# A chunked delta-rule layer and a top-1 expert layer on eight cores: when GpSimd issues the gathers and scatters of the expert stage

### Which function is being tuned?

```python
def ffn(x, Wr, br, We1, be1, We2, be2):          # x: (8, 2048, 1024), 4 experts, F = 4096
    logits = jnp.einsum('blh,he->ble', x, Wr) + br
    top_expert = jnp.argmax(logits, axis=-1)
    mask = jax.nn.one_hot(top_expert, 4, dtype=x.dtype)
    out = jnp.zeros_like(x)
    for e in range(4):
        h1 = jax.nn.relu(jnp.einsum('blh,hf->blf', x, We1[e]) + be1[e])
        oe = jnp.einsum('blf,fh->blh', h1, We2[e]) + be2[e]
        out = out + mask[..., e:e + 1] * oe
    return out

# attn: gated delta-rule recurrence over chunks, 8 heads of 128 (not touched by the change)
x = x + attn(layernorm(x), W_write, W_gate, W_out, W_beta, W_alpha, dt_bias, A_log)
x = x + ffn(layernorm(x), Wr, br, We1, be1, We2, be2)
```

### Which lines change?

The helpers that issued four gathers or two scatters in one go are split into single ones. Before, at the start of block b, GpSimd issued four gathers for block b + 1, then the first weight gather, then both scatters of block b - 1. Now the gathers for block b + 2 are issued within the second layer of block b, one behind the weight gathers 0, 2, 5 and 7; the two scatters stand before the weight gathers 0 and 1 of the next block's first layer, each behind a wait for two more groups of TensorE. The waits that protect the token slot and the bias tiles move along: the slot of block b + 2 is that of block b - 1, whose scatters are issued in the same block b. The first two blocks' gathers are issued ahead of the loop, but for one bias.

```diff
--- before.py
+++ after.py
@@ -417,31 +417,45 @@
     eng.drain()
     eng.wait_ge(k.sem.s_idx, 1)
     last_token, last_weight, last_bias = eng.to_reg(2047), eng.to_reg(4095), eng.to_reg(511)
-    gather_tokens(nc, eng, k, dr, 0, last_token, last_bias)
+    for u in range(2):
+        gather_rows(nc, eng, k, dr, 0, u, last_token)
+    gather_bias1(nc, eng, k, dr, 0, last_bias)
+    gather_bias2(nc, eng, k, dr, 0, last_bias)
+    for u in range(2):
+        gather_rows(nc, eng, k, dr, 1, u, last_token)
+    gather_bias1(nc, eng, k, dr, 1, last_bias)
     for b in range(NB):
-        if b + 1 < NB:
-            if b >= 2:
-
-                eng.wait_ge(d_y(k, (b + 1) % 3), 32 * ((b - 2) // 3 + 1))
-            eng.wait_ge(k.sem.s_be2, b + 1)
-            if b >= 1:
-                eng.wait_ge(k.sem.s_relu, 32 * b)
-            gather_tokens(nc, eng, k, dr, b + 1, last_token, last_bias)
         for c in range(8):
+            if b > 0 and c < 2:
+                eng.wait_ge(k.sem.s_h1, 32 * b + 4 * c + 2)
+                eng.wait_ge(k.sem.s_y, 4 * b)
+                scatter_rows(nc, eng, k, out_d, b - 1, c, last_token)
+            if b == 0 and c == 2:
+                eng.wait_ge(k.sem.s_be2, 1)
+                gather_bias2(nc, eng, k, dr, 1, last_bias)
             if b + 1 < NB:
                 eng.wait_ge(k.sem.s_h1, 32 * b + 4 * c + 4)
                 nc.gpsimd.indirect_dma_start(out=k.w1f(c), out_offset=None, in_=dr["we1t"][:], in_offset=rows_at(k.widx_u[:, b + 1, c:c + 1]),
                                              bounds_check=last_weight, oob_is_err=False).then_inc(d_w1(k, c), 16)
-            if c == 0 and b > 0:
-                eng.wait_ge(k.sem.s_y, 4 * b)
-                scatter_tokens(nc, eng, k, out_d, b - 1, last_token)
         for c in range(8):
             if b + 1 < NB:
                 eng.wait_ge(k.sem.s_g2f, 8 * b + c + 1)
                 nc.gpsimd.indirect_dma_start(out=k.w2f(c), out_offset=None, in_=dr["we2t"][:], in_offset=rows_at(k.widx_u[:, b + 1, c:c + 1]),
                                              bounds_check=last_weight, oob_is_err=False).then_inc(d_w2(k, c), 16)
+            if b + 2 < NB:
+                if c in (0, 2):
+                    if b >= 1:
+                        eng.wait_ge(d_y(k, (b + 2) % 3), 32 * ((b - 1) // 3 + 1))
+                    gather_rows(nc, eng, k, dr, b + 2, c // 2, last_token)
+                if c == 5:
+                    eng.wait_ge(k.sem.s_relu, 32 * b + 32)
+                    gather_bias1(nc, eng, k, dr, b + 2, last_bias)
+                if c == 7:
+                    eng.wait_ge(k.sem.s_be2, b + 2)
+                    gather_bias2(nc, eng, k, dr, b + 2, last_bias)
     eng.wait_ge(k.sem.s_y, 4 * NB)
-    scatter_tokens(nc, eng, k, out_d, NB - 1, last_token)
+    for u in range(2):
+        scatter_rows(nc, eng, k, out_d, NB - 1, u, last_token)
     for slot in range(3):
         eng.wait_ge(d_y(k, slot), 32 * ((NB + 2 - slot) // 3))
 
@@ -502,22 +516,26 @@
     nc.gpsimd.memset(k.xs, 0.0).then_inc(k.sem.s_dw, 1)
 
 
-def gather_tokens(nc, eng, k, dr, b, last_token, last_bias):
-    for u in range(2):
-        nc.gpsimd.indirect_dma_start(out=k.x2g(b % 3, u), out_offset=None, in_=dr["x2d"][:],
-                                     in_offset=rows_at(k.slot_u[:, 2 * b + u:2 * b + u + 1]),
-                                     bounds_check=last_token, oob_is_err=False).then_inc(d_xg(k, b % 3), 16)
+def gather_rows(nc, eng, k, dr, b, u, last_token):
+    nc.gpsimd.indirect_dma_start(out=k.x2g(b % 3, u), out_offset=None, in_=dr["x2d"][:],
+                                 in_offset=rows_at(k.slot_u[:, 2 * b + u:2 * b + u + 1]),
+                                 bounds_check=last_token, oob_is_err=False).then_inc(d_xg(k, b % 3), 16)
+
+
+def gather_bias1(nc, eng, k, dr, b, last_bias):
     nc.gpsimd.indirect_dma_start(out=k.be1g(b % 2), out_offset=None, in_=dr["be1t"][:], in_offset=rows_at(k.bidx_u[:, b:b + 1]),
                                  bounds_check=last_bias, oob_is_err=False).then_inc(d_be1(k, b % 2), 16)
+
+
+def gather_bias2(nc, eng, k, dr, b, last_bias):
     nc.gpsimd.indirect_dma_start(out=k.be2g, out_offset=None, in_=dr["be2t"][:], in_offset=rows_at(k.bidx_u[:, b:b + 1]),
                                  bounds_check=last_bias, oob_is_err=False).then_inc(k.sem.d_be2, 16)
 
 
-def scatter_tokens(nc, eng, k, out_d, b, last_token):
-    for u in range(2):
-        nc.gpsimd.indirect_dma_start(out=out_d[:], out_offset=rows_at(k.slot_u[:, 2 * b + u:2 * b + u + 1]),
-                                     in_=k.x2g(b % 3, u, 0, 1024), in_offset=None,
-                                     bounds_check=last_token, oob_is_err=False).then_inc(d_y(k, b % 3), 16)
+def scatter_rows(nc, eng, k, out_d, b, u, last_token):
+    nc.gpsimd.indirect_dma_start(out=out_d[:], out_offset=rows_at(k.slot_u[:, 2 * b + u:2 * b + u + 1]),
+                                 in_=k.x2g(b % 3, u, 0, 1024), in_offset=None,
+                                 bounds_check=last_token, oob_is_err=False).then_inc(d_y(k, b % 3), 16)
 
 
 def prog_tensor(nc, eng, k):
```

### Where does the old version spend its time?

One profiled execution on the slowest core, in us unless ns is written; L12 is line 12 of the kernel. 1 busy time (PEld: TensorE's weight loads), 2 busy tenths in 40 slices (PEclk: granted clock), 3 DMA queues, 4 the chain that ended last, 5 costly groups with the idle time before them and its releaser, 6 DMA issues.

```text
span 1356.2 us, 22811 instructions; the slowest of 8 cores (1320.0 to 1356.2 us)
## 1 busy us (share of the span) xinstructions
PE 1061.2 (78%) x8188; PEld 708.7 (52%) x8188; DVE 431.8 (32%) x956; ACT 472.0 (35%) x940; POOL 421.0 (31%) x482
## 2 busy tenths in 40 slices
PE   1536567678877887852999898989898989898995
PEld 1424345455554555531756475656566665657572
DVE  6675746575566545542010101010100101010100
ACT  2226253466555565410404131313222231314130
POOL 3142332228223433003342423242323232324200
PEclk9966877897799888965998999989898989898998
DMA  5641567663980110184710399849976993101000
GB/s 129 125 76 38 75 78 119 88 92 69 118 110 33 48 48 33 48 249 147 227 34 19 67 197 197 165 114 186 191 160 142 195 216 99 48 1 48 1 2 0
DMA packets 49802, 136.65 MB, mean 101 GB/s; under 512 B 23152, under 2 KB 24096, under 8 KB 41504
## 3 DMA queue, kind: packets, MB, share of 16 engines
q0 software_dynamic: 39616, 94.29, 39.7%
q1 hardware_dynamic: 10080, 40.91, 10.4%
HBM read 427.84 MB, written 36.72 MB: 343 GB/s over the span
## 4 chain that ended last, share of the span: by engine, by line
PE 65%; DVE 10%; ACT 10%; issue 8%; DMA 2%; DVEq 2%; POOL 1%; ACTq 1%; POOLq 0%; SPq 0%
PE pq L911 26%; PE pq L927 22%; PE pq L786 5%; ACT arena L1576 3%; DMA x2d<-arena 2%; PE pq L880 2%; ACT arena L1580 2%; DVE arena L1059 1%; DVE arena L1209 1%; ACT arena L1551 1%; DVE arena L1259 1%; PE pq L940 1%; DVE arena L1221 1%; PE pq L731 1%; DVE arena L1201 1%
## 5 line engine op out<-in xcount | busy, mean ns | idle before, releaser
L911 PE MATMUL pq<-arena 128*128 128x256 bf16 x2816 | 341.1, 286 | 48.3 <-ACT arena L1501 32.3
L911 PEld LDWEIGHTS pq<-arena 128*128 128x128 bf16 x2816 | 287.1, 103 | 102.8 <-issue 55.6
L1501 ACT ACTIVATE arena<-pq,arena 128x256 bf16<-128x256 f32 x352 | 164.7, 474 | 470.4 <-PE pq L911 467.3
L927 PE MATMUL pq<-arena 128*128 128x512 bf16 x1408 | 309.0, 379 | 0.0
L927 PEld LDWEIGHTS pq<-arena 128*128 128x128 bf16 x1408 | 136.9, 98 | 159.1
L1404 DVE COPY arena<-pq 128x1024 bf16<-128x1024 bf16 x22 | 15.2, 692 | 531.9 <-PE pq L940 531.9
L433 POOL DMA_INDIRECT arena<-we1t,widx_u x80 | 79.8, 997 | 204.9 <-PE pq L911 198.4
L441 POOL DMA_INDIRECT arena<-we2t,widx_u x80 | 79.1, 989 | 205.7 <-PE pq L927 200.2
L467 POOL TENSOR_TENSOR arena<-arena 128x1024 bf16<-128x1024 bf16 x16 | 31.6, 1977 | 252.6 <-PE pq L719 236.6
L786 PE MATMUL pq<-arena 128*128 128x512 bf16 x256 | 76.2, 452 | 0.1
L731 PE MATMUL pq<-arena 128*128 128x512 bf16 x256 | 68.0, 426 | 0.0
(11 more groups left out here) (220 smaller groups left out, 1430.3 us busy)
## 6 DMA issues: line engine op xcount, KB each, us to landing
arena<-x SPq DMA_DIRECT2D x29, 512.0 KB, 4.6
x2d<-arena SPq DMA_DIRECT2D x16, 513.0 KB, 8.1
w1b<-we1t POOLq DMA_DIRECT2D x16, 512.0 KB, 16.6
w2b<-we2t POOLq DMA_DIRECT2D x16, 512.0 KB, 23.3
arena<-w1b SPq DMA_DIRECT2D x8, 1024.0 KB, 19.6
arena<-w2b SPq DMA_DIRECT2D x8, 1024.0 KB, 18.1
arena<-wwT POOLq DMA_DIRECT2D x1, 2048.0 KB, 20.5
arena<-woT POOLq DMA_DIRECT2D x1, 2048.0 KB, 18.0
```

The costliest lines, as they stand in the source:

```text
L911: mm = nc.tensor.matmul(pk[i % 3][:, 0:256], k.w1(c)[:, kc, fi * 128:(fi + 1) * 128], k.xhT(b % 2)[:, kc, :], start=(kc == 0), stop=(kc == ...
L927: mm = nc.tensor.matmul(pk[4 + u * 2 + jh][:, 0:512], k.h1(c * 4 + fs)[:, u * 128:(u + 1) * 128], k.w2(c)[:, fs, jh * 512:(jh + 1) * 512], ...
L1501: s.activation(k.h1(f), k.pk[(b * 32 + f) % 3][:, 0:256], AF.Relu, bias=k.be1g(b % 2)[:, f:f + 1]).then_inc(k.sem.s_relu, 1)
```

### How long did it take before?

| what | value |
|---|---|
| time, median of 3 runs | 1348.67 us (1344.48 to 1349.51) |
| profiled execution: its own time | 1358.05 us |
| profiled execution: span of the slowest core (core 7) | 1356.2 us |
| spans of the 8 cores | 1320.0 to 1356.2 us |
| PE busy | 1061.2 us (78%) |
| POOL busy | 421.0 us (31%), 482 instructions |
| L911 PE, first layer | x2816, 341.1 us |
| L927 PE, second layer | x1408, 309.0 us |
| expert stage on core 7, first L911 to last L927 | 640.3 to 1340.0 us |

### What happened to the run time?

Faster: a run takes 3.2% less time than it did.

The changed kernel took 1306.64 us (median of 10 runs, lowest 1303.24) against 1348.6 us (median of 10 runs of the kernel before in the same comparison). The ratio is 0.9681, 95% interval 0.9662 to 0.970: 3.2% faster. In the profiled execution the slowest core is now core 6, with a span of 1307.3 us (core 6 had 1345.4 before, core 7 1356.2). Every core became shorter: cores 0 to 3 from 1320.0-1329.1 to 1283.6-1297.5 us, cores 4 to 7 from 1329.3-1356.2 to 1297.5-1307.3 us.

What follows compares the result with a forecast made beforehand. It took TensorE to bound the expert stage, slowed at each first layer's start by dense GpSimd issues. 1349 us less 60 gained plus 18 given back made about 1306 us, range 1274 to 1332.

Steps and rivals of the forecast that it cites:

- The block's loss of 8.3 us: Start of a middle block's first layer: 64.8 us taken where 56.5 could do, from ReLU gaps and half clock under dense issues.
- the sum: Kernel time from 1349 us: minus 60 gained over nine blocks, plus 18 given back, about 1306.
- Size of what is left: Block's start after the change: six issues still nearly in a row, priced at 0 to 3 us of loss, about 1.5.
- The part given back: Second layer into next first layer: GpSimd waits for scatters, then bursts some eleven issues; three blocks keep most of 8 us, 18 us.
- the 109 us of busy DMA: At new weights: DMA busy for 0.95 and then 0.72 of two blocks, about 109 us; two faster blocks last 115.
- the forecast mechanism: Expert stage: moving three of four gathers into the second layer, where TensorE waits for no ReLU, would give 60 us.
- The strongest way to a slower kernel: Second layer: the scatter wait holds back the next expert's weights, TensorE waits 25 us at each of three changes; about 1375 us.

### Why was the prediction right, and which of its steps was missing?

**The main cause** is twofold, one part for each half of the chip; the 1348.6 us became 1306.64 because both were lifted. On cores 4 to 7, which set the time, GpSimd's transfers of the expert stage, issued eight in a row 1.3 us apart at the start of each block, held up the first layer: 36.3 us a block on core 7, 32.3 to 37.7 on cores 4 to 6, where an undisturbed one takes 28. The fourth to ninth ReLU of a block on core 7 before (start, us, and in brackets the idle time ahead); the last of the eight issues ended at 711.5 us:

```profile
704.57 0.47 ACT L1501 ACTIVATE arena<-pq,arena 128x256 bf16<-128x256 f32 x1 [0.54 <-PE pq L911]
707.57 0.47 ACT L1501 ACTIVATE arena<-pq,arena 128x256 bf16<-128x256 f32 x1 [2.52 <-PE pq L911]
710.53 0.47 ACT L1501 ACTIVATE arena<-pq,arena 128x256 bf16<-128x256 f32 x1 [2.49 <-PE pq L911]
713.48 1.20 ACT L1501 ACTIVATE arena<-pq,arena 128x256 bf16<-128x256 f32 x3 [2.48 <-PE pq L911]
```

The change moved three of the four gathers into the second layer, where TensorE waits for no ReLU, and ordinary blocks of core 7 came down to first layers of 28.5 to 29.5 us. It is the run of issues in that place: with four issues added there that moved no row, all nine first layers of core 7 went back to 36.0 to 36.6 us and the kernel to 1354.81 us; with the gathers put back together at the block's end, still two blocks ahead, the kernel took 1347.34 us, a ratio of 1.0011 to the kernel before. Whether the number of issues in a row or their spacing counts was not separated. On cores 0 to 3 TensorE no longer waits for token rows in the second layer (40.8 us on core 0, 50.5 on core 3 before); that part the prediction didn't have, see below.

**The block's loss of 8.3 us was read rightly, for core 7.** The prediction took the last block, without gathers, as the pace of TensorE (56.5 us with the transposes), and named two parts of the loss: gaps of some 5 us and 3 us more at half clock. After the change the block that took 64.8 us takes 57.1, at a granted clock of 1.00 instead of 0.95: gaps and low clock went together. But core 7 was the worst core of an execution of 1358.05 us, and the sum took its loss off the median of 1349. In the same execution the first layers of blocks 1 to 9 add up to 327 us on core 7 and to 305, 307 and 318 on cores 6, 4 and 5, where nine undisturbed ones take 252.

**Size of what is left.** It priced the six issues that remain nearly in a row at about 1.5 us a block. Seven of the nine blocks of core 7 (all but 4 and 6) take 57.9 us in the mean, 1.4 us over 56.5, with block 5 (60.3 us) among them; the six such blocks of core 6 take 57.5.

**The part given back.** It forecast that scatters would queue behind new weights, that GpSimd would wait for them in the second layer, and that some eleven issues would then run as a burst into the next first layer, in three blocks, for 18 us. Core 6 shows waits of 14.2, 20.1 and 18.3 us and first layers of 33.6, 39.6 and 40.7 us behind them, three long blocks that cost 27 us against its ordinary ones (62.2, 68.1 and 69.2 us against 57.5). On core 7 the waits were 19.3, 17.0 and 9.8 us; the last was short enough for its burst to end within the second layer, and the two long blocks (68.9 and 67.2 us against 57.9) cost 20 us. So core 7 has 9 x 7.0 = 63 us gained and 20 given back, net 42 or 43, where 60 and 18 were forecast (by its own terms, nine times 8.3 less 1.5, the first is 61, which gives the 1306; the 109 us of busy DMA come to 108). Core 6, which now ends last, is another matter: its first layers of blocks 1 to 9 fell by 17 us only (304.5 to 287.7), and 12 us more came from the second layers of blocks 4 and 6, which had waited for token rows (34.8 and 34.6 us against 28.5). So the size of the sum fits one core, and that the kernel's time fell by the same 42 us is in part luck. With a fourth slot of token rows, so that GpSimd waits for scatters a block older, all first layers of blocks 1 to 9 on cores 6 and 7 took 28.6 to 29.6 us and the kernel 1291.84 us. This shows that the wait and its burst, not the weight traffic, was the price.

The Trainium skill, page "DMA: Bandwidth & Descriptors", says in "SWDGE vs HWDGE vs iDMA" that only one queue is allocated for transfers issued by GpSimd, and in "Two DMAs through the same engine are not ordered" that within one queue of a DMA engine descriptors start in order. By that, a scatter issued behind sixteen weight gathers has their traffic ahead of it. The trace agrees: waits for scatters, up to 20.1 us on cores 4 to 7 and up to 40.9 on cores 0 to 3, are found three times on each core, as often as the expert changes, and on core 7 in blocks with DMA shares of 0.93, 0.91 and 0.78; where the share is 0.10 to 0.17 there is none.

**The step that was missing: cores 0 to 3.** The prediction read one core, the slowest, and spoke of its loss as the expert stage's. On cores 0 to 3 the same eight issues in a row delay no ReLU (0.40 us between them) and first layers took 28.0 us before and after; nineteen in a row on core 3 after the change delay none either. These cores lost their time in the second layer, 40.8 us on core 0 and 50.5 us on core 3, where TensorE waited in three blocks for token rows whose gathers were issued behind all the new weights; they ended at 1320 to 1329 us. Had only the forecast mechanism worked, they would have stayed there and set a time of some 1329 us or more, 23 us over the forecast. They gained because the row gathers now stand behind one and three of the eight second-layer weight gathers. That the number came out at 1306 rests on this second gain, which the sum did not have: cores 0 to 3 ended 22 to 38 us earlier. With the gathers behind the last weight gather, nominally still two blocks ahead, these cores went back to a median of 1323 us, so the place among the weight gathers does it, not the count of blocks. (It was expected that the lead of two blocks would keep them under 1305 us.)

**The strongest way to a slower kernel** was that the wait for scatters holds back the next expert's weights, at 25 us for each change of expert (1375 us as stated, 1381 by its own terms). It exists in a smaller size: on cores 0 and 3 TensorE now waits 7.2 and 16.9 us in all for second-layer weights, where it waited for none before. The second layers concerned are 10 and 24 us longer for it in all, on core 2 27; with the fourth slot, and so without the wait for scatters, it is 8, 12 and 11. What is left there is not from that wait. On cores 4 to 7 no second layer grew.

**Scatters apart.** With both scatters put back together and the gathers left spread, two executions took 1302.89 and 1308.69 us and ordinary first layers of core 7 28.7 to 29.4 us: this part of the change did nothing that was measured.

**What stays open.** Why a run of issues delays the handshake, and why on cores 4 to 7 alone; the added issues that moved no row still brought 32 packets each of 4 or 32 bytes, so GpSimd's work and this small traffic are not told apart. That it is the signals from TensorE that come late, and not ScalarE that is slow, is argued and not shown: a ReLU takes 474 ns in either kernel, three run in a row once they are released, and some of the late ones have "remote" as their releaser. The Trainium skill, page "SBUF — State Buffer", section "SBUF: two separate sides", says that TensorE and ScalarE wait on no port of others and that transfers don't slow compute. The 474 ns agree with it, and so does the run in which the added issues moved no row and the delay was there all the same; the delay measured here is ahead of the ReLU, not in it.

### What carries over to other kernels?

An engine that only issues transfers can set the pace of two others: spread its issues over the stage that has no close handshake, and look at every core, since cores of one die may lose by it while the others lose nothing. A lead is worth what stands ahead of the transfer in its queue, not the number of blocks by which it is early. And before a wait is moved earlier, ask what its release will set free at once: here a 20 us wait turned thirteen spread issues back into a burst, and one more buffer, with the wait for scatters a block older, brought the ratio to the kernel before from 0.9681 to 0.958, some 14 us.

### What did the runs show of the hardware?

- On cores 4 to 7, from the third or fourth of a row of indirect transfers issued 1.3 us apart, ReLUs that wait for TensorE start about 3 us apart (707.57, 710.53 and 713.48 us on core 7 before) instead of 0.87 us. It needs no row to be moved: issues whose indices are all out of bounds do it as well. On cores 0 to 3 it was seen in none of the six profiled executions, not even with nineteen issues 1.26 us apart.
- Two issues in a row don't do it: in the last block of core 7 before, with two scatters 1.29 us apart, no ReLU was later than 0.14 us. Four in a row and two more after a pause of 1.9 us, in block 1 of core 7 after, made none later than 0.8 us.
- An indirect transfer whose indices are all out of bounds costs GpSimd as much as one that moves rows: 1.00 us in the mean of the 36 added here, 1.00 us for the gathers of token rows before. It still brings 32 packets, of 4 and 32 bytes.
